# First attention written out pair by pair, with its maxima spread, its values read in place and its queries projected as rounded products

### What is the reference?

```python
def _L0_xattn_ref(query, context, w_q, w_kv, w_out, b_out):
    q = query @ w_q
    kv = context @ w_kv
    k, v = jnp.split(kv, 2, axis=-1)
    ...
    scores = jnp.einsum('bhqd,bhkd->bhqk', q, k) * SCALE
    attn = jax.nn.softmax(scores, axis=-1)
    out = jnp.einsum('bhqk,bhkd->bhqd', attn, v)
    ...
    return out @ w_out + b_out

x = x + _L0_xattn_ref(_layernorm(x, axis=-1), ctx_768, L0_xattn_w_q, L0_xattn_w_kv, L0_xattn_w_out, L0_xattn_b_out)
...
```

### Which lines change?

Every loop over batches and pairs of the first attention is written out. In `attend` the maxima of the next pair stand singly, between half score tiles, from before the first scores on, and score tiles 3 to 5 move ahead of the first value products. VectorE spreads the four reciprocals of the pair before over the reductions. The value products read `v_all` and the copies into `v_pair` go. The query weights are split once into high and low parts, kept in DRAM and loaded pair by pair; the turned rows are split once a batch; a projection is then six rounded products in place of two at full precision. Pair 0 takes its weights from the tiles in which they were split. The tail of the context is loaded into both halves of its tile. The split of a batch's context on ScalarE moves from after exponentials 4 and 6 to after 1 and 3.

```diff
                 if pr.g != 0:
                     pe.wait_ge(s_mkept, 2 * pr.g)
-                pe.matmul(ps_x[:], wq[:, u, 0, :], xnT[:, 0, :], start=True, stop=False)
-                pe.matmul(ps_x[:], wq[:, u, 1, :], xnT[:, 1, :], start=False, stop=True).then_inc(s_kq, 1)
+                for c in range(DCH):
+                    pe.matmul(ps_x[:], high[:, c, :], xnT[:, c, :], start=(c == 0), stop=False)
+                    pe.matmul(ps_x[:], low[:, c, :], xnT[:, c, :], start=False, stop=False)
+                    mm = pe.matmul(ps_x[:], high[:, c, :], xnT_low[:, c, :], start=False, stop=(c == DCH - 1))
+                mm.then_inc(s_kq, 1)
...
-                                   v_pair[:, pr.set, t, hd * HD0:(hd + 1) * HD0], prob[:, t % RING, hd, :],
+                                   v_all[:, t, (2 * pr.p + hd) * HD0:(2 * pr.p + hd + 1) * HD0],
+                                   prob[:, t % RING, hd, :],
...
-                scores(pr, 0)
-                scores(pr, 1)
-                maxima(2)
+                if pr.p == 0:
+                    scores(pr, 0)
+                    scores(pr, 1)
+                    if pr.g:
+                        pe.wait_ge(s_x, QT * (pr.g // NP))
+                    maxima(2)
+                else:
+                    maxima(1)
+                    scores(pr, 0)
+                    maxima(1)
+                    scores(pr, 1, among())
+                    maxima(1)
                 scores(pr, 2, among())
                 maxima(1)
-                pe.wait_ge(s_vp[pr.set], 16 * pr.loads)
-
+                scores(pr, 3, among())
+                maxima(1)
+                scores(pr, 4, among())
+                if pr.p == 0:
+                    maxima(1)
+                scores(pr, 5, among())
+                maxima(1)
                 pe.wait_ge(s_oraw, pr.g)
                 probs_v(pr, 0)
                 probs_v(pr, 1)
                 maxima(2)
-                for t in (3, 4, 5):
-                    scores(pr, t, among())
-                    maxima(1)
                 probs_v(pr, 2)
                 probs_v(pr, 3)
-                maxima(2)
+                maxima(1)
                 scores(pr, 6, among())
                 maxima(1)
...
+                if turned is not None:
+                    probs_v(pr, KT - 2)
+                    probs_v(pr, KT - 1)
+                    pe.wait_ge(s_xnT, turned + 1)
+                    pe.wait_ge(s_xl, turned + 1)
                     project_q(nn)
-                    if turned is not None:
-                        pe.wait_ge(s_cl, 2 * (turned + 1))
+                    pe.wait_ge(s_cl, 2 * (turned + 1))
                     project_k(nn)
...
+            def split_turned_low(b):
+                dve.wait_ge(s_xnT, b + 1)
+                nc.vector.tensor_tensor(xnT_low[:], ps_m[:], xnT[:], ALU.subtract).then_inc(s_xl, 1)
...
+            INVERTED_AT = (0, 9, 11, 12)
+
             def attend(before, nx, nn, split=None, measured=None, scaled=None):
-                if before is not None:
-                    invert(before, 0)
-                    invert(before, 1)
                 if nx is not None:
                     for c in range(MS):
-                        if before is not None and c in (4, 12):
-                            invert(before, 2 if c == 4 else 3)
+                        for qt in range(QT):
+                            if before is not None and INVERTED_AT[qt] == c:
+                                invert(before, qt)
                         take_max(nx, c)
```

More of the change, by code:

```diff
@@ L60, in pair @@
     return Pair(b, p, p // 2, p % 2)
[L63 to L70, removed]
 def row_statistics(nc, dve, xb, stats, mv, veps, s_ln, before):
@@ L102, in normalise_rows, with first_attention @@
     scale_rows(nc, dve, xb, mv, rstd, xn, s_rstd, count, s_ln)
-def first_attention(nc, ident, ident_r, ones, mhalf, d, wk_parts, ctx_parts, x_next):
+def first_attention(nc, ident, ident_r, ones, mhalf, d, wq_parts, wk_parts, ctx_parts, x_next):
     with ExitStack() as ctx:
@@ L127, in first_attention @@
         wv = sb("wv", [P, 4, H0 * HD0], F32R)
-        wq = sb("wq", [P, 2, DCH, P])
+        wq = sb("wq", [P, 2, 2 * DCH, P], F32R)
         wk = sb("wk", [P, 2, 4, P], F32R)
@@ L136, in first_attention @@
         xn = sb("xn", [P, QT, D])
-        xnT = sb("xnT", [P, DCH, NQ])
+        xnT = sb("xnT", [P, DCH, NQ], F32R)
+        xnT_low = sb("xnT_low", [P, DCH, NQ], F32R)
         v_all = sb("v_all", [P, KT, H0 * HD0])
-        v_pair = sb("v_pair", [P, 2, KT, P])
         k_hh = sb("k_hh", [P, 2, 2, NK], F32R)
@@ L178, in first_attention @@
         s_w = [sem("w_loaded0"), sem("w_loaded1")]
-        s_vp = [sem("v_pair0"), sem("v_pair1")]
         s_ln = sem("ln_steps")
@@ L183, in first_attention @@
         s_tr = sem("transposed")
-        s_xnT = sem("xnT_ready")
+        s_xnT = sem("xnT_high")
+        s_xl = sem("xnT_low")
+        s_qw = sem("raw_query_weights")
+        s_qh = sem("query_weights_high")
+        s_qlo = sem("query_weights_low")
+        s_qs = sem("wq_parts_stored")
         s_vps = sem("v_projected")
@@ L218, in first_attention @@
         raw_k = oT[:, 4:8, :].rearrange("p (c a) n -> p c (a n)", c=2)
+        raw_q = prob[:, 0:2, :, :].rearrange("p c a n -> p c (a n)")
+        high_q = q_hm[:].rearrange("p u a n -> p u (a n)")
+        low_q = q_hl[:].rearrange("p u a n -> p u (a n)")
         pieces_k = k_hh[:].rearrange("p u h k -> p (u h) k")
@@ L239, in load_w @@
                 u = pr.set
-                sp.dma_start(wq[:, u], d["wq"][bass.ds(col, 1)].rearrange("a (c k) n -> k (a c) n", k=P)
+                sp.dma_start(wq[:, u, :, :].bitcast(F32),
+                             wq_parts[bass.ds(col, 1), :, :, :].rearrange("a p c n -> p (a c) n")
                              ).then_inc(s_w[u], 16)
@@ L257, in move @@
                     sp.dma_start(dst.bitcast(F32), src.bitcast(F32)).then_inc(s_stk, 16)
-                if not (isinstance(nx.g, int) and nx.g < 2):
+                if nx.g >= 2:
                     sp.wait_ge(s_qk, KT * nx.g - KT)
@@ L283, in load_context @@
                              ).then_inc(s_ctx, 16)
-                sp.dma_start(ctx_raw[0:DC1, 1, :],
-                             d["ctxT"][bass.ds(b, 1), P:DC, :].rearrange("a k n -> k (a n)")
-                             ).then_inc(s_ctx, 16)
+                for half in (slice(0, DC1), slice(DC1, P)):
+                    sp.dma_start(ctx_raw[half, 1, :],
+                                 d["ctxT"][bass.ds(b, 1), P:DC, :].rearrange("a k n -> k (a n)")
+                                 ).then_inc(s_ctx, 16)
             def store(b):
@@ L301, in batch @@
                                  part[:].bitcast(F32)).then_inc(s_cs, 16)
[L303 to L306, removed]
                 stack(pair(b, 1), pair(b, 2))
@@ L312, in batch @@
                 sp.dma_start(x_res[:], x_view[:, bass.ds(b * QT, QT), :]).then_inc(s_xres, 16)
[L313 to L316, removed]
+                for p in range(2, NP - 2):
+                    stack(pair(b, p), pair(b, p + 1))
                 stack(pair(b, NP - 2), pair(b, NP - 1))
-                load_values(pair(b, NP - 2))
                 if not last:
@@ L323, in batch @@
                 stack(pair(b, NP - 1), None if last else pair(b + 1, 0))
-                load_values(pair(b, NP - 1))
                 if not last:
@@ L334, in _ @@
                          d["wk"][:, P:DC, :].rearrange("a k n -> k a n")).then_inc(s_raw, 16)
+            for c in range(DCH):
+                sp.dma_start(raw_q[:, c, :].rearrange("p (a n) -> p a n", a=NP),
+                             d["wq"][:, c * P:(c + 1) * P, :].rearrange("a k n -> k a n")).then_inc(s_qw, 16)
             sp.dma_start(bout[:], d["bout"]).then_inc(s_const, 16)
@@ L344, in _ @@
                              ).then_inc(s_ws, 16)
+            sp.wait_ge(s_qh, DCH)
+            sp.wait_ge(s_qlo, DCH)
+            for n, part in enumerate((high_q, low_q)):
+                for c in range(DCH):
+                    sp.dma_start(wq_parts[:, :, n * DCH + c, :].rearrange("a p n -> p a n"),
+                                 part[:, c, :].bitcast(F32).rearrange("p (a n) -> p a n", a=NP)
+                                 ).then_inc(s_qs, 16)
             sp.wait_ge(s_ws, 64)
-            load_w(pair(0, 0), 0)
+            sp.wait_ge(s_qs, 2 * DCH * 16)
             load_w(pair(0, 1), 1)
             stack(pair(0, 0))
[L349 to L352, removed]
+            for b in range(B):
+                batch(b, b == 0, b == B - 1)
             store(B - 1)
@@ L370, in project_k @@
                 u = pr.set
+                if pr.g == 0:
+                    pe.wait_ge(s_wh, 6)
+                    pe.wait_ge(s_wl, 4)
+                    pe.wait_ge(s_zero, ZEROS)
                 for n in range(2):
@@ L373, in project_k @@
                     for context, piece, rows in ctx_weights:
```

(135 more changed lines are left out.)

7 lines of the change are left out of this document (removed).

### What does the profiler show before the change?

How to read it: one execution, slowest core, us unless ns; L and a number is a source line. 1 busy time by engine, 2 the same in 40 slices (tenths; PEclk the granted TensorE clock), 3 DMA queues, 4 the chain that set the end, 5 groups by cost and what they waited for, 6 DMA issues and landing times. The chain is left out here.

```text
span 3372.9 us, 45846 instructions
## 1 busy us (share of the span) xinstructions
PE 3174.2 (94%) x14076; PEld 1847.8 (55%) x14076; DVE 2309.7 (68%) x3670; ACT 1630.0 (48%) x1848; POOL 1302.4 (39%) x610
## 2 busy tenths in 40 slices
PE   6999999999999999999999969799999999999578
PEld 4556556556556556555565536555555555555358
DVE  4674674674674675665665634588888888888589
ACT  3443443443443443443434422266666666565378
POOL 1764674674764665655756652300000000000102
PEclk9999999999999999999999989889999999999798
DMA  6554563553554545545445523223223322323202
GB/s 188 122 132 110 132 139 108 130 145 97 121 140 102 132 124 126 126 106 136 117 110 130 127 64 112 71 62 67 50 66 72 68 50 64 68 48 64 70 13 88
DMA packets 250579, 336.97 MB, mean 100 GB/s; under 512 B 35912, under 2 KB 170896, under 8 KB 250448
## 3 DMA queue, kind: packets, MB, share of 16 engines
q1 hardware_dynamic: 250448, 335.45, 41.0%
HBM read 81.57 MB, written 27.26 MB: 32 GB/s over the span
## 5 line engine op out<-in xcount | busy, mean ns | idle before, releaser
L863 POOL TENSOR_TENSOR a_prob_sum<-a_prob_sum,a_prob 128x1024 f32<-128x1024 f32 x384 | 923.6, 2405 | 115.1 <-ACT a_prob L588 89.5
L588 ACT ACTIVATE a_prob<-a_t 128x1024 f32<-128x1024 f32 x512 | 518.1, 1025 | 743.1 <-PE a_t L433 735.8
L731 DVE TENSOR_REDUCE a_mhalves<-a_m 128x1 f32<-128x512 f32 x1024 | 688.8, 690 | 171.5 <-PE a_m L397 163.7
L1615 ACT ACTIVATE a_prob<-a_t 128x1024 f32<-128x1024 f32 x512 | 497.4, 1025 | 183.8 <-PE a_t L1456 183.0
L1712 DVE TENSOR_REDUCE a_mhalves<-a_m 128x1 f32<-128x512 f32 x807 | 537.9, 686 | 60.9 <-PE a_m L1435 54.7
L440 PE MATMUL a_o<-a_prob,a_v_pair 128*64 128x512 f32 x2048 | 496.4, 606 | 0.0
L397 PE MATMUL a_m<-a_kh_n,a_qz 128*128 128x512 f32 x1024 | 409.0, 430 | 20.0 <-DVE a_mhalves L731 8.4
L863 POOL TENSOR_TENSOR a_prob_sum<-a_prob 128x1024 f32<-128x1024 f32 x64 | 151.6, 2369 | 592.1 <-ACT a_prob L588 592.1
L1435 PE MATMUL a_m<-a_vh,a_qz 128*128 128x512 f32 x807 | 337.6, 438 | 9.5 <-DVE x_sb L1784 4.4
L425 PE MATMUL a_t<-a_q_hl,a_k_hh 128*128 128x512 f32 x1024 | 334.9, 408 | 10.4 <-DMA a_k_hh<-a_kh_n 10.0
L433 PE MATMUL a_t<-a_q_hm,a_k_lm 66*128 66x512 f32 x1024 | 322.8, 396 | 0.0
(11 more groups left out here) (256 smaller groups left out, 4162.1 us busy)
## 6 DMA issues: line engine op xcount, KB each, us to landing
a_k_hh<-a_kh_n SPq DMA_DIRECT2D x256, 256.0 KB, 4.5
a_k_lm<-a_kl_n SPq DMA_DIRECT2D x128, 256.0 KB, 4.9
a_v_pair<-a_v_all SPq DMA_DIRECT2D x64, 512.0 KB, 5.3
a_wk<-wk_parts SPq DMA_DIRECT2D x64, 256.0 KB, 2.9
a_q_hl<-a_qz SPq DMA_DIRECT2D x128, 128.0 KB, 2.4
a_q_hm<-a_qz SPq DMA_DIRECT2D x128, 128.0 KB, 2.4
a_q_hl<-a_ql_n SPq DMA_DIRECT2D x128, 128.0 KB, 2.4
a_vs<-a_vh SPq DMA_DIRECT2D x256, 64.0 KB, 2.3
```

The costliest lines, as they stand in the source:

```text
L588: nc.scalar.activation(prob[:, t % RING], ps_t[t % 2][:, :, :], ACT.Exp, scale=SCALE0).then_inc(s_exp, 1)
L731: nc.vector.tensor_reduce(mhalves[:, qt, hd, n:n + 1], ps_m[:, n, :], AX.X, ALU.max).then_inc(s_max, 1)
L863: nc.gpsimd.tensor_tensor(acc, prob[:, (t - 1) % RING] if t == 1 else acc, prob[:, t % RING], ALU.add).then_inc(s_acc, 1)
L1615: nc.scalar.activation(prob[:, t % RB, 2 * j:2 * j + 2, :], ps_t[j][:, :, :], ACT.Exp, scale=SCALE1).then_inc(s_exp, 1)
```

### How fast was the old version?

| what | value |
|---|---|
| median of three runs | 3373.15 us (3372.2 to 3376.74) |
| profiled execution | 3374.68 us, span 3372.9 us |
| PE busy | 3174.2 us (94%) |
| DVE busy | 2309.7 us (68%) |
| ACT busy | 1630.0 us (48%) |
| POOL busy | 1302.4 us (39%) |
| 200 to 450 us, of 250 us | PE 244.19, DVE 161.35, ACT 105.01, POOL 150.85 us |
| granted clock in that stretch | 1.00 |
| last write of `o_raw` (pair 64) | starts at 1980.6 us |

### Did it help?

New time over old: 0.9773, so faster.

The changed kernel takes 3299.93 us (median of four runs, 3297.44 to 3300.51), beside 3374.94 us for the kernel before on the same chip: a ratio of 0.9773, 95% interval 0.9755 to 0.979, 75 us less. The span falls from 3372.9 to 3295.6 us.

What follows compares the result with a forecast made beforehand. The prediction took TensorE's stream to bound the first attention, held back in places by VectorE. Its terms, -45 - 28 - 7 + 5 = -75 us, gave a likeliest time of 3298 us, range 3255 to 3345 us.

Steps and rivals of the forecast that it cites:

- spreading the maxima and delaying reciprocals: Score and maxima part of a head pair: recovers about 0.7 of 1.1 us lost to VectorE, 64 x 0.7 = 45 us.
- the projection: Query projection on TensorE: 1.82 us as two full-precision products, 1.38 us as six rounded; 64 x 0.44 = 28 us less.
- copies and loops: Value copies and loops of the first attention: mostly hidden, their removal given 7 us.
- added work: Query weights' split at the start and once-a-batch subtraction for the turned rows' low part: on the path, about 5 us.
- Main cause: First attention: TensorE sets the pace; other engines' work costs time only where it holds TensorE back.
- The way to a slower kernel: First maximum waiting for split keys, engines for straight-line instructions: 0.8 us a pair gives 3425 us; slower by over 0.2%: 0.06.

### Why the prediction came out near, and which of its terms were wrong

The forecast was 3298 us, made of -45 us for spreading the maxima and delaying reciprocals, -28 us for the projection, -7 us for copies and loops, and +5 us of added work. The kernel went from 3374.94 to 3299.93 us (ratio 0.9773, 0.9755 to 0.979). The total agrees in part by luck: the projection brought about 13 us less than forecast, and the loops with the copies about 13 us more.

- **Main cause, rightly named.** TensorE was kept waiting by VectorE, which takes 680 to 690 ns to reduce one maximum and 0.94 us for a reciprocal between them. With 11 of the 16 maxima of a pair spread one to each half score tile, ahead of the value products, and three of four reciprocals beside these, the score and maxima stretches of an ordinary pair shrink from 13.04 to 11.89 us. With both put back in the changed kernel it takes 3340.5 us, so together they bring 40.6 us of the 75; the forecast said 45.
- **The split of that term was coarse.** I took the losses as about 1.1 us a pair, of which 0.7 would come back. 48 products at the 0.23 us pace are 11.04 us, so about 2.0 us of the 13.04 were lost, and 1.15 us came back. Part was given back: since a maximum now comes first in a pair, it waits for the split keys once a batch, 2.43 us from denominators to next product in place of 0.96 us: 7 x 1.47 = 10 us, which is inside the 40.6. With the old order this wait is not there (1.01 us).
- **Neither part works alone**, which the forecast did not see. In the changed kernel, the new order with reciprocals at their old places took 3351.36 us, 10.9 us more than with both old; the old order with the new places took 3366.29 us, 25.8 us more. In both, TensorE stands for about 0.5 us at a reciprocal that falls among score tiles. A reciprocal must fall where TensorE runs value products, and the order decides where that is.
- **The projection was mis-sized: 14.8 us and not 28.** The forecast compared 1.82 us, measured for two full-precision products, with 6 x 0.23 = 1.38 us for six rounded ones. The first product behind the value products takes about 0.1 us more than the next of its kind, whichever kind it is: of the two full-precision ones the first took 517.36 - 516.40 = 0.96 us, which leaves 0.86 us for the second, and of the six rounded ones the first takes 0.34 us and the others 0.23 us. The 1.82 us held this extra and the 1.38 us did not, so the projection takes 1.50 us and an ordinary pair gains 0.32 us, not 0.44. Where VectorE's work on the next batch sets the time, seven pairs of the 63, the pair gains nothing. With the full-precision products put back alone the kernel took 3314.77 us. The Trainium skill, "FP8 and Floating Point Precision", section TensorE Precision Notes, says that true FP32 makes four passes through the array. The trace comes near to that: 0.86 us for the second full-precision product beside 0.23 us for a rounded one, a ratio of 3.7.
- **The loops were worth 20 us, not part of 7.** The forecast took them and the value copies as mostly hidden. The loops written out alone took the kernel before from 3377.08 to 3357.09 us, nearly all at the ends of batches and in the first pair behind them. The removal of the value copies, put into the same 7 us, brought nothing that can be measured (3354.66 beside 3357.09 us).
- **The added work, forecast at 5 us,** was the split of the query weights at the start and a subtraction once a batch. The start shows nothing: the copy that ends the first pair starts at 94.1 us, 94.7 before. Once a batch there is a cost. With order and reciprocals put back, an ordinary pair takes 24.6 us where it took 24.9 with only the loops written out, but the pair in which rows are turned takes 26.6 us in both, and the one behind it 25.1 where it took 24.9. Beside the 0.3 us that an ordinary pair gains, these two together fall short by about 0.9 us a batch, some 6 us in all, near the forecast. No run isolates it, so what it comes from is open.
- **The way to a slower kernel that the forecast named** was a wait of the first maximum for the split keys at every pair, and engines that wait for their instructions in straight-line code. The first maximum does wait, but for long only once a batch. Straight-line code alone made the kernel 20 us faster; whether an engine waited for instructions somewhere in it no run shows.

In sum, from the distance between the first and the last pair: 19.6 us for the loops, 0.1 us for the copies, 40.8 us for order and reciprocals, 14.6 us for the projection, 75.1 of 77.4 us. The first two were measured by edits to the kernel before and the last two by edits to the changed one, so that they add up this closely need not hold exactly. The rest was not isolated and holds a gain and a loss. The wait for the last addition of a batch, moved behind two score tiles, cuts the batch end from 33.7 to 32.9 us, 6 us in all; against it stands the cost once a batch told above. The move of the context's split on ScalarE was not measured by itself either: in one pair of the trace it held TensorE for 2.08 us.

### What carries over to other kernels?

When small products feed a slower reader, place them at the reader's pace and place the reader's other work in the same step: of this pair of edits each cost time by itself. Test such parts as a two by two table, not one at a time. A price read from rows should hold what comes first in its group: here the first product behind another kind cost 0.1 us more, and the forecast counted it on one side only. Read idle time from distances between starts against the pace of a full stretch, since TensorE's busy share stood at 94% both before and after 75 us had gone.

### What was unexpected of the hardware?

A loop over batches cost far more at its end than within. Between VectorE's last addition of a batch and its first reduction of the next lay 4.40 us in the loop kernel and 2.46 us written out, and the whole first attention lost 20 us to its loops. The Trainium skill, "Advanced Engine Details and Errata", section Control Flow Timing, gives about 108 ns for a compare and branch. The trace differs if one such branch is all there is: TensorE alone started 1.01 us after the addition, against 0.05 us. The measurement decides that the end of a batch costs more here. It is not the jump back alone, as an engine's next instruction was late without one: at the seventh end, where the loop is left, TensorE still started 0.70 us after the addition. Whether instructions had to be brought in is not shown by these runs.

The inner loops, by contrast, were almost free: pairs of one batch took 25.0 us in loops and 24.9 us written out. And a reciprocal of 128 columns takes 944 ns on VectorE, more than the 680 ns of a maximum over 512 columns.
